# Row-loaded vectors, weights on their own semaphores and idle transposes at the start of a two-layer graph transformer kernel

### Which function is being tuned?

```python
# x: (64, 128, 256) f32, adj: (64, 128, 128) f32: 64 graphs of 128 nodes, D = 256, 8 heads
def layer0(hidden, adjacency, Wq, bq, Wk, bk, Wv, bv, Wo, bo, g1, b1, g2, b2, Wf1, bf1, Wf2, bf2):
    normed = layernorm(hidden, g1, b1)
    q, k, v = (heads(normed @ W + b) for W, b in ((Wq, bq), (Wk, bk), (Wv, bv)))
    logits = einsum('bhnd,bhmd->bhnm', q, k) / sqrt(32) + (2 * adj - 1)
    weights = softmax(logits) * (0.25 + 0.75 * adj)
    weights = weights / max(weights.sum(-1), 1e-6)
    hidden = hidden + (weights @ v) @ Wo + bo
    h2 = layernorm(hidden, g2, b2)
    return hidden + gelu(h2 @ Wf1 + bf1) @ Wf2 + bf2
def layer1(x, bias, W1, a_src1, a_dst1, g1, b1, W2, a_src2, a_dst2, g2, b2):
    # graph_attention: h = x @ W; e = leaky_relu(h.a_src + h.a_dst, 0.2) + bias; softmax(e) @ h
    attn = graph_attention(layer_norm(x, g1, b1), bias, W1, a_src1, a_dst1) + x      # 8 heads
    return graph_attention(layer_norm(attn, g2, b2), bias, W2, a_src2, a_dst2) + attn  # 1 head
```

### Which lines change?

- Vectors: they are loaded as rows, 128 numbers a row, into two cleared tiles; the first five by ScalarE's queue, the others by SyncE's, behind the weights of the feed-forward part. TensorE transposes each tile, and VectorE copies the columns out of PSUM.
- Loads: the first chunk of x comes as two transfers, then Wq, Wk and Wv, each on a semaphore of its own, then the first adjacency and Wo.
- Splits: ScalarE makes the high parts of Wq, Wk and Wv, VectorE the low ones. The first product of q waits for the low part of Wq, that of k for Wk, that of v for Wv. The columns for q and k are made ahead of the first layer norm's transposes, those for v behind the products of k; the handling of the adjacency in the first step comes later.
- Idle turns: 20 transposes of the identity ahead of the first transposed rows and 12 behind them, with results that nothing reads.
- The 8 bias columns of Wf1 in step 1 of stage A come in four portions of two columns between other work, instead of all at once.
- Step 1 of stage C: the products `c_h_out(0)` and `c_h_out(1)` come ahead of the second ratios. The later steps keep their order.
- VectorE prepares the scores of the second graph attention in chunk 2 of stage B instead of the last but one.

```diff
...
         sb("region", [P, REGION // 4 + 8])
+        col_rows = [sb(f"col_rows{n}", [P, P]) for n in range(2)]
...
-        w_qkv, w_out, w_ff, w_l1, w_cols, w_late = (sem(n) for n in ("w_qkv", "w_out", "w_ff", "w_l1", "w_cols", "w_late"))
+        w_q, w_k, w_v, w_out, w_ff, w_l1, w_cols, w_late = (
+            sem(n) for n in ("w_q", "w_k", "w_v", "w_out", "w_ff", "w_l1", "w_cols", "w_late"))
+        x_half = sem("x_half")
+        rows_clear, rows_turned, w_hi = sem("rows_clear"), sem("rows_turned"), sem("w_hi")
         s_ident = sem("s_ident")
...
+            def split_lo(name, gain_at, n):
+                hi, lo = whl[name]
+                for kt in range(KT):
+                    dve.wait_ge(w_hi, n * KT + kt + 1)
+                    done(dve.scalar_tensor_tensor(out=lo[:, kt, :], in0=stage[name][:, kt, :], scalar=cols[:, gain_at + kt:gain_at + kt + 1],
+                                                  in1=hi[:, kt, :].bitcast(F32), op0=ALU.mult, op1=ALU.subtract))
+                setup_at[name] = steps[0]
+            for n in range(2):
+                dve.memset(col_rows[n][:], 0.0).then_inc(rows_clear, 1)
             done(dve.memset(exp_bias[:], LOG_3_4 - 1.0))
-            dve.wait_ge(x_in[0], 16)
+            setup_at["constants"] = steps[0]
+            dve.wait_ge(x_half, 16)
             for g in range(G):
+                if g == 2:
+                    dve.wait_ge(x_in[0], 16)
                 stats(0, 0, g)
...
             aggr(0)
-            setup_at["constants"] = steps[0]
+            dve.wait_ge(rows_turned, 1)
+            done(dve.tensor_copy(cols[:, 0:10], BK[:, 5, D:D + 10]))
+            setup_at["cols"] = steps[0]
             normalise(0, 0)
-            dve.wait_ge(w_cols, 16 * len(first_cols))
-            dve.wait_ge(w_qkv, 48)
-            split("wq", 8)
+            settle()
+            split_lo("wq", 8, 0)
             ln_lo(CA)
-            split("wk", 8)
-            split("wv", 8)
-            setup_at["splits"] = steps[0]
             dve.wait_ge(setup_pe, 1)
             done(dve.tensor_tensor(bcol[:, 0:4], BK[:, 4, 0:4], cols[:, 2:6], ALU.add))
-            done(dve.tensor_tensor(bv_col[:], BK[:, 4, 4:6], cols[:, 6:8], ALU.add))
             settle()
...
             setup_at["projections"] = steps[0]
-            done(dve.tensor_copy(bv_wide[:], bv_col[:].unsqueeze(2).to_broadcast([P, KT, P])))
-            setup_at["wide"] = steps[0]
+            split_lo("wk", 8, 1)
+            split_lo("wv", 8, 2)
+            def late_columns():
+                dve.wait_ge(rows_turned, 2)
+                done(dve.tensor_copy(cols[:, 10:30], BK[:, 5, D + P + 10:D + P + 30]))
+                setup_at["late"] = steps[0]
+            def value_bias():
+                dve.wait_ge(setup_pe, 2)
+                done(dve.tensor_tensor(bv_col[:], BK[:, 4, 4:6], cols[:, 6:8], ALU.add))
+                settle()
+                done(dve.tensor_copy(bv_wide[:], bv_col[:].unsqueeze(2).to_broadcast([P, KT, P])))
+                setup_at["wide"] = steps[0]
...
                 dve.wait_ge(w_late, 16 * (len(later_cols) + 2))
-                dve.wait_ge(setup_pe, 2)
+                dve.wait_ge(setup_pe, 3)
                 done(dve.tensor_tensor(bo_bc[:], BK[:, 5, 0:D], bo_bc[:], ALU.add))
...
-                dve.wait_ge(setup_pe, 3)
+                dve.wait_ge(setup_pe, 4)
                 done(dve.tensor_scalar(cb[:], marks[:, 6:7], FACTOR_SHIFT, None, ALU.mult))
...
                         a_pt_out(sp, 1 - par, pp, 0)
-                    if pp == 0 and not tail:
+                    if pp == 0 and not tail and not first:
                         a_ft_out(i, par)
...
                         aggr(i + CA + 1)
+                    if pp == 0 and first:
+                        value_bias()
+                        a_ft_out(i, par)
+                    if pp == 1 and first:
+                        late_columns()
             adj_turn(0, 0)
...
                         (lambda: setup_scores(0), lambda: setup_sums(1, 0), lambda: setup_sums(1, 1))[g]()
-                    if isinstance(i, int) and i == NC - 2 and g == 0:
+                    if i == 2 and g == 0:
                         setup_scores(1)
...
-                gate(x_in[par], half * 16)
-                sp.dma_start(x_all[:, bass.ds(i * G * D, G * D)].rearrange("p (g d) -> p g d", d=D),
-                             x[bass.ds(i * G, G)].rearrange("g p d -> p g d")).then_inc(x_in[par], 16)
-                gate(adj_t, i - 1)
-                load_adj(i, par)
-                if isinstance(i, int) and i == 0:
-                    for w, name in ((wq, "wq"), (wk, "wk"), (wv, "wv")):
-                        sp.dma_start(stage[name][:], kp(w)).then_inc(w_qkv, 16)
+                if i == 0:
+                    for n, landed in ((0, x_half), (1, x_in[0])):
+                        sp.dma_start(x_all[:, 2 * n * D:(2 * n + 2) * D].rearrange("p (g d) -> p g d", d=D),
+                                     x[2 * n:2 * n + 2].rearrange("g p d -> p g d")).then_inc(landed, 16)
+                    for w, name, landed in ((wq, "wq", w_q), (wk, "wk", w_k), (wv, "wv", w_v)):
+                        sp.dma_start(stage[name][:], kp(w)).then_inc(landed, 16)
+                    load_adj(i, par)
                     sp.dma_start(stage["wo"][:], kp(wo)).then_inc(w_out, 16)
+                else:
+                    gate(x_in[par], half * 16)
+                    sp.dma_start(x_all[:, bass.ds(i * G * D, G * D)].rearrange("p (g d) -> p g d", d=D),
+                                 x[bass.ds(i * G, G)].rearrange("g p d -> p g d")).then_inc(x_in[par], 16)
+                    gate(adj_t, i - 1)
+                    load_adj(i, par)
                 if isinstance(i, int) and i == 1:
...
                         sp.dma_start(stage[name][:], kp(w)).then_inc(w_ff, 16)
+                    for dst, r in ((bo_bc, bo), (bf2_bc, bf2)):
+                        sp.dma_start(dst[:], r.partition_broadcast(P)).then_inc(w_late, 16)
+                    sp.wait_ge(rows_clear, 2)
+                    for vec, at in later_cols:
+                        n = vec.shape[0] // P
+                        sp.dma_start(col_rows[1][at:at + n, :], vec.rearrange("(k p) -> k p", p=P)).then_inc(w_late, 16)
...
                     sp.wait_ge(setup_pool, 3)
-                    sp.wait_ge(setup_pe, 2)
+                    sp.wait_ge(setup_pe, 3)
             for r in range(2):
...
                 w = stage[name]
-                pool.wait_ge(w_late, 16 * (len(later_cols) + 2))
+                pool.wait_ge(setup_dve, setup_at["late"])
                 pool.tensor_tensor(scaled[name][:], w[:],
...
         def _(act):
-            def load_columns(vectors, signal):
-                for vec, at in vectors:
-                    n = vec.shape[0] // P
-                    with nc.allow_non_contiguous_dma("a vector as columns"):
-                        act.dma_start(cols[:, at:at + n], vec.rearrange("(k p) -> p k", p=P)).then_inc(signal, 16)
-            load_columns(first_cols, w_cols)
-            for dst, r in ((bo_bc, bo), (bf2_bc, bf2)):
-                act.dma_start(dst[:], r.partition_broadcast(P)).then_inc(w_late, 16)
-            load_columns(later_cols, w_late)
+            act.wait_ge(rows_clear, 1)
+            for vec, at in first_cols:
+                n = vec.shape[0] // P
+                act.dma_start(col_rows[0][at:at + n, :], vec.rearrange("(k p) -> k p", p=P)).then_inc(w_cols, 16)
+            act.wait_ge(s_ident, 6)
+            act.activation(warm[:], zero_g[:], ACT.Exp)
+            def weight_hi(name, landed):
+                act.wait_ge(setup_dve, setup_at["cols"])
+                act.wait_ge(landed, 16)
+                for kt in range(KT):
+                    act.activation(whl[name][0][:, kt, :], stage[name][:, kt, :], ACT.Copy, scale=cols[:, 8 + kt:9 + kt]).then_inc(w_hi, 1)
...
                     if pp == 0 and not tail:
-                        a_adj(i, par)
                         if first:
+                            weight_hi("wk", w_k)
+                            weight_hi("wv", w_v)
                             act.wait_ge(setup_dve, setup_at["projections"])
+                        else:
+                            a_adj(i, par)
                     if not first:
...
                             a_qk_out(i, par, 2)
+                            if first:
+                                a_adj(i, par)
                         else:
...
                             a_v_out(i, par, 1)
-            act.wait_ge(s_ident, 6)
-            act.activation(warm[:], zero_g[:], ACT.Exp)
             act.wait_ge(setup_dve, setup_at["constants"])
             act.wait_ge(s_clear, 2)
+            weight_hi("wq", w_q)
             chunks(act, a_step)
...
-                pe.wait_ge(w_cols, 16 * len(first_cols))
-                pe.wait_ge(w_qkv, 48)
-                for n, name in enumerate(("wq", "wk", "wv")):
```

(48 more changed lines are left out.)

### What does the profiler show before the change?

How to read it: one execution, slowest core, us unless ns; L and a number is a source line. 1 busy time by engine, 2 the same in 40 slices (tenths; PEclk the granted TensorE clock), 3 DMA queues, 4 the chain that set the end, 5 groups by cost and what they waited for, 6 DMA issues and landing times.

```text
span 1095.2 us, 39179 instructions
## 1 busy us (share of the span) xinstructions
PE 1043.2 (95%) x15924; PEld 915.1 (84%) x15924; DVE 799.9 (73%) x1921; ACT 710.2 (65%) x1718; POOL 405.0 (37%) x642
## 2 busy tenths in 40 slices
PE   5999999999999989999999999999989999979997
PEld 5888888888888868889988998898878888868886
DVE  4577777777777777865656565655678989858996
ACT  2777767777767754555455545555678888847774
POOL 3531121121111104332113211312367888877773
PEclk9999999999999999999999999999989999988999
DMA  9221111221110002110011001110000100001222
GB/s 239 55 46 42 41 41 41 58 62 41 41 41 12 12 2 59 27 32 21 21 28 29 23 21 28 31 40 1 22 23 19 29 19 19 13 3 59 78 78 98
DMA packets 82476, 43.67 MB, mean 40 GB/s; under 512 B 42912, under 2 KB 77984, under 8 KB 82336
## 3 DMA queue, kind: packets, MB, share of 16 engines
q1 hardware_dynamic: 78016, 41.44, 13.9%
q10 hardware_dynamic: 4320, 0.28, 0.3%
HBM read 21.25 MB, written 12.58 MB: 31 GB/s over the span
## 4 chain that ended last, share of the span: by engine, by line
PE 83%; DVE 5%; issue 4%; POOL 3%; ACT 2%; SPq 1%; DMA 1%; POOLq 0%; DVEq 0%; ACTq 0%
PE BK L1344 8%; PE BK L1346 8%; PE BK L1345 8%; PE BK L1473 6%; PE BK L1447 5%; PE BK L1560 5%; PE BK L1561 5%; PE BK L1562 5%; PE BK L1459 4%; PE BK L1440 3%; PE BK L1360 3%; PE BK L1369 3%; PE BK L1607 3%; PE BK L1361 2%; PE BK L1362 2%
## 5 line engine op out<-in xcount | busy, mean ns | idle before, releaser
L1192 ACT ACTIVATE gf<-BK,bcol 128x512 f32<-128x512 f32 x128 | 88.2, 689 | 160.0 <-PE BK L1346 146.5
L965 POOL TENSOR_TENSOR ve<-mv,eps_l 128x4 f32<-128x4 f32 x64 | 18.2, 284 | 438.1 <-DVE mv L314 419.4
L1108 ACT ACTIVATE e_sb<-BK,nmx 128x128 f32<-128x128 f32 x512 | 142.1, 408 | 28.3 <-DVE nmx L501 28.3
L597 DVE TENSOR_TENSOR gl<-gf,gh 128x512 fp32r<-128x512 f32 x128 | 100.8, 790 | 68.4 <-ACT gh L1193 66.6
L1560 PE MATMUL BK<-wf_hi,gh 128*128 128x256 f32 x512 | 142.7, 279 | 1.8 <-DVE gl L597 1.8
L1561 PE MATMUL BK<-wf_hi,gl 128*128 128x256 f32 x512 | 141.8, 277 | 0.0
L1562 PE MATMUL BK<-wf_lo,gh 128*128 128x256 f32 x512 | 141.7, 277 | 0.0
L507 DVE TENSOR_TENSOR pt_sb<-BK,ft 128x512 f32<-128x512 f32 x128 | 85.2, 687 | 59.3 <-PE BK L1447 57.8
L1128 ACT ACTIVATE xn<-x_all,neg_mr,rstd 128x256 f32<-128x256 f32 (+1 forms) x188 | 103.6, 610 | 4.7 <-POOL neg_mr L974 4.4
L1344 PE MATMUL BK<-xh,wf_hi 128*128 128x512 f32 x256 | 99.9, 390 | 1.4 <-DVE xl L341 0.8
L1346 PE MATMUL BK<-xh,wf_lo 128*128 128x512 f32 x256 | 100.9, 394 | 0.0
(11 more groups left out here) (207 smaller groups left out, 2760.8 us busy)
## 6 DMA issues: line engine op xcount, KB each, us to landing
x_all<-in_x_dram SPq DMA_DIRECT2D x16, 512.0 KB, 4.7
out_dram<-y SPq DMA_DIRECT2D x16, 512.0 KB, 2.9
xn<-tb_ln SPq DMA_DIRECT2D x240, 32.0 KB, 1.9
adj_in<-in_adj_dram SPq DMA_DIRECT2D x64, 64.0 KB, 3.6
adj_kept<-adj_tr SPq DMA_DIRECT2D x16, 256.0 KB, 2.3
adj_in<-adj_kept SPq DMA_DIRECT2D x16, 256.0 KB, 2.6
s_wf<-in_L_gnn_Wf_dram SPq DMA_DIRECT2D x2, 1024.0 KB, 7.2
s_w<-in_L_gnn_W_dram SPq DMA_DIRECT2D x2, 256.0 KB, 2.9
```

Source lines behind the costliest of these rows:

```text
L597: dve.tensor_tensor(gl[:, f, :], gf[f % 2][:], gh[:, f, :].bitcast(F32), ALU.subtract).then_inc(b_gl, 1)
L1108: e = act.activation(e_sb[:, j, :], LE[:, r, q, :], ACT.Exp, bias=nmx[:, j:j + 1], scale=1.0)
```

### What were the times without the change?

| | |
|---|---|
| time, median of 3 runs | 1096.09 us (1095.07 to 1099.65) |
| the profiled execution | 1097.07 us, its span 1095.2 us |
| PE busy | 1043.2 us (95%), 15924 matmuls |
| DVE busy | 799.9 us (73%) |
| ACT busy | 710.2 us (65%) |
| POOL busy | 405.0 us (37%) |
| chain that ended last | PE 83%, DVE 5%, issue 4%, POOL 3%, ACT 2% |
| DMA | 43.67 MB, 82476 packets, 42912 of them under 512 B |
| busy in the first 10 us (two windows of 5 us) | PE 0.00 and 0.00 us, DVE 0.06 and 2.68 us |
| PE busy from 10 to 25 us | 4.33, 4.62 and 5.00 of 5 us |
| granted PE clock from 35 to 40 us | 0.66; 1.00 in the other windows up to 100 us |

### What was predicted before the run?

PE was taken to bound the kernel nearly everywhere; the beginning, step 1 of stage A and stage C sum to 5.4 + 1.5 + 0.8 = 7.7 us, giving 1088.4 us, between 1084.5 and 1092.5 us.

### Did it help?

Change in run time: -0.48%.

| | kernel before | kernel after |
|---|---|---|
| time, median of 11 runs of each | 1097.98 us (1095.07 to 1101.25) | 1092.76 us (1090.76 to 1095.56) |
| ratio, 95% interval | | 0.9952 (0.9937 to 0.9966) |
| span of the profiled execution | 1095.2 us | 1091.2 us |

A forecast was written before the change was run, and what follows sets the result against it.

The forecast's parts named there:

- the beginning: Start of the kernel: first product of q 5.5 us sooner, faster first products and shorter waits; net 5.4 us.
- the dealt-out columns: Step 1 of stage A: the 32 column records, dealt out, cost less of the slow stretch behind them; 1.5 us.
- The idle transposes: Start of the kernel: idle turns give back half of 1.8 us lost by some nine products at 0.43 us.
- The term of stage C: Stage C: moved products fill 1.4 us of PE's 2.07 us idle before the second ratios; 0.8 us remain.
- The step that failed: Whole kernel: PE bounds it nearly everywhere, so time taken off its idle or slow stretches stays off; 7.7 us.
- The base: Whole kernel: first median of the kernel before, 1096.09 us, from which the 7.7 us were subtracted.
- The strongest way to the other side: End of the first step: second rows land late, PE stalls and slows; 6 us given back, ending near 1094.5 us.

The follow-up runs named there:

- the first experiments: Four kernels: kernel before with 68 more waits (1102.54 us); kernel after with wide idle products (1091.62 us), without idle transposes (1094.43 us), with stage C's old order (1094.35 us).

### Why was the prediction right about the beginning and wrong about the time?

The kernel gained 5.2 us by the medians because TensorE makes its first product of q 5.6 us sooner and the products of q and those of step 1 of stage A step at 0.23 us where they stepped at 0.43; it gained less than the 7.7 us forecast above all because 2.1 us were lost again, in the step behind the loop of stage C, at a stop of TensorE that came and went with the place of the loop in its program.

**The main cause of the gain was forecast, its parts were not.** The prediction put the beginning and the dealt-out columns at 5.4 + 1.5 = 6.9 us. Measured from the starts of the same VectorE instructions in both traces, the kernel after leads by 6.8 us at 62 to 80 us; this difference is called the lead. The chain no longer goes through Wv and the split of three weights: TensorE's first product of q starts at 12.61 us instead of 18.25, where 12.5 to 13 was forecast.

**The idle transposes were given too small a share.** The prediction let them give back half of 1.8 us. With them taken out the lead at 62 to 80 us was 4.3 us, so they carry 2.5 us of the 6.8. Without them not only the products of q stepped at 0.43 us instead of 0.23, but also the 16 columns took twice as long (1.84 us for eight instead of 0.95). With 2.5 us for them and 1.5 for the columns, 2.8 us of the 6.8 remain for the earlier start, where the prediction had 4.5: the sum came out right with its terms wrong in opposite directions, which was luck. These shares come from one trace each. In four traces with the same program at the start the first product of q came between 11.82 and 12.85 us, so that each is good to about half a microsecond.

**The dealt-out columns came near the forecast, but not every time.** The prediction gave 1.5 us to making the 8 bias columns of Wf1 in four portions, as the products behind them had stepped at 0.43 us. With the columns in one piece again the granted clock fell to 0.69 of full speed from 30 to 35 us, where it had been 1.00, and 1.5 us of lead were missing over that step; the kernel took 0.9981 (0.9968 to 0.9995) of the time before. But in the kernel before with nothing but 68 idle instructions added, the columns also stood in one piece, and the granted clock stayed at 1.00 behind them and the products stepped at 0.23 us. So what the portions save depends on whether the clock would have fallen: it did in two traces of three with one piece, and in none of five with portions. The two steps go with two values of the clock: with the columns in one piece the granted clock was 0.50 from 30 to 32 us, where the products step at 0.43 us, and 1.00 from 35 to 40 us, where they step at 0.23. (At the start a lower clock is the author's reading of the steps alone: the profile gives a granted clock of 1.00 there even while products step at 0.43 us.) What brings it down the runs do not show: in the kernel before, the profile counts PE as busy for all of 25 to 35 us, with the columns in it, and the clock fell behind them.

**The term of stage C was too large.** The prediction gave 0.8 us to two products moved ahead of the second ratios in step 1 of stage C. The wait of 2.07 us before those ratios fell to 0.66 us, as forecast, but the ratios came only 0.35 us sooner against the rest, and what released them was VectorE's `pp` in both traces. The forecast was 0.8 us. With the old order put back the wait was 2.07 us again and the 0.35 us were gone.

**The step that failed is that the sum had no term for where the code lies.** The prediction said that PE bounds the kernel nearly everywhere, so that time taken off its idle or slow stretches should stay off. Of the lead, 6.5 us were left at the end of stage B and 6.2 us at the end of stage C's loop, and in the step behind it 2.1 us went, by a stop of TensorE of 2.10 us for which the profile names no engine or transfer. The 34 transposes that the change adds, with their weight loads and two semaphore instructions, move the loop by 70 places in TensorE's program. Its last instruction stood directly ahead of a border between blocks of 256 instructions and now stands 69 behind it. Four findings carry this. All such stops of more than 0.6 us lie at places that are 193 more than a multiple of 256. With 68 idle instructions added to the kernel before and nothing else, stops of 1.48 and 1.52 us came up at the very places of the kernel after, 20929 and 21697. With the order of stage C put back they stayed. And with 176 idle instructions added to the kernel after, which put the loop into six blocks, the stop behind the loop was gone, the lead stayed at 8.0 us there, and the kernel took 1089.07 us, 0.9921 (0.9894 to 0.9947) of before, against 0.9952 (0.9937 to 0.9966) for the kernel after. These intervals overlap, so the time alone only makes it likely; the traces show the place. The length of the stop varies: at the same place it was 2.10 us in the kernel after and 1.48 to 1.55 us in the three other kernels that have it, one trace each.

**The base was low.** The forecast subtracted 7.7 us from 1096.09 us, a median of three runs. Over eleven runs the kernel before took 1097.98 us, and over 35 runs beside the first experiments 1098.38 us. Of the 4.4 us between the forecast of 1088.4 us and the 1092.76 us measured, 1.9 us are this and 2.5 us the smaller gain. The range ended at 1092.5 us, too near for both together.

**The strongest way to the other side was real, but small.** The prediction feared that the rows of the later vectors, queued behind the feed-forward weights, land late, that TensorE stands still at their transpose and slows down, and that 6 us are given back. These rows did land behind the feed-forward weights and TensorE did wait for them, for 0.51 us and not for 6.

What stays open: the traces differ in stage C by more than the stops. The granted clock falls there at other times in each kernel: with the order put back it was 0.66 from 810 to 820 us, behind a stop of 2.03 us, and the lead fell there from 7.4 to 2.1 us, while in the kernel after it stayed at 1.00 behind a stop of 1.48 us. From one trace of each kernel it can't be told what of that follows from the code. Nor is a seventh block enough for the stop behind the loop. The kernels that end their loop 67 to 69 places behind the border have it, in four traces of four; those that end it 6 or 17 behind (without idle transposes, and with three wide products in their place) have a stop of 0.59 or 0.89 us at the border and none behind the loop. Why is open.

### What carries over to other kernels?

A change that adds or removes instructions ahead of a loop also moves the loop in the code, by 70 places here: when the lead in a trace is lost at a place that was not edited, look for idle time with the releaser "issue", count the instructions up to it in order of the program, and try the kernel again with instructions that do nothing added in a queue that has room. Track the lead along the whole run before explaining a total. Take the base of a forecast from as many runs as there are: the medians of the same kernel lay between 1096.1 and 1098.4 us here.

### What did the runs show of the hardware that was not expected?

- TensorE stopped for 0.6 to 2.1 us at places of its program that lie whole multiples of 256 apart, in the first pass of a loop, and in four kernels for 1.5 to 2.1 us at the third of them behind the loop, 10.4 us after the start of its last product in each of the four. With the loop in six blocks the stops in stage C summed to 2.0 us (with the padding in stage B) and 3.9 us (before), in seven blocks to 4.6 to 6.3 us (six kernels). Right behind a taken branch the longest stop for "issue" was 0.23 us.
- PE busy for about as long at the start left its products at different paces. Twenty 128x128 transposes from 1.82 us and twelve behind them had the columns at 8.17 us at the faster pace (0.95 us for eight), and in all four traces with them the columns ran so. Six 128x512 halves of wide products, with PE busy from 1.81 to 5.6 us and from 6.2 us on, had them at the slower one (1.71 us for eight), up to 18 us. That is one trace, and it has a gap of 0.6 us that the others lack, so the reason is not shown.
- An instruction of two waits that are already met takes 0.106 us of TensorE's queue, by the records of the 68 at the start, and 176 of them between the wide products of stage B cost little: to the end of stage B the lead fell from 6.8 to 6.2 us with them and from 6.8 to 6.5 us without.
